# A graph attention layer: ScalarE makes the norm's root, takes the transposed sums and makes the scaled values

## The edit

VectorE's `make_u` (one product over 16 tiles and a spread of the gain, per head) becomes sixteen scaled copies and a spread on ScalarE. GpSimd's power becomes a logarithm and an exponential on ScalarE. ScalarE copies the transposed sums from their bank into `sums_s`, and VectorE adds to that copy; the bank is released by ScalarE's copy. The first preparations stand at tiles 29 to 32 (27 to 30), VectorE's statistics and what follows them two tiles later, and the order of ScalarE's work in a batch is changed.

```diff
@@ -799,7 +799,7 @@
         for k in range(G_END):
             behind[n * NT + 1 + k].append(("end", n - 1, k))
     for i in range(G_TR // 2):
-        behind[27 + i] += [("prep", 2 * i), ("prep", 2 * i + 1)]
+        behind[29 + i] += [("prep", 2 * i), ("prep", 2 * i + 1)]
     for i in range(G_PJ // 2):
         behind[37 + i] += [("prep", G_TR + 2 * i), ("prep", G_TR + 2 * i + 1)]
     behind[46].append(("prep", MEAN))
...
@@ -1014,20 +1018,13 @@
         @block.gpsimd
         def _(pool):
             pool.memset(ident[:], 0.0).then_inc(pool_step, 1)
-            pool.memset(half_neg[:], -0.5).then_inc(pool_step, 1)
+            pool.memset(eps_c[:], EPS).then_inc(pool_step, 1)
             pool.memset(ones[:], 1.0).then_inc(const_ready, 1)
             pool.memset(ones_h[:], 1.0).then_inc(const_ready, 1)
             pool.wait_ge(pool_step, 2)
             pool.affine_select(out=ident[:], in_=ident[:], compare_op=ALU.not_equal, fill=1.0, base=0,
                                pattern=[[-1, P]], channel_multiplier=1).then_inc(const_ready, 1)
             for b in range(B):
-
-                pool.wait_ge(mv_ready, b + 1)
-                pool.sem_inc(waited, 1)
-                nc.gpsimd.tensor_scalar(var_eps[:], mv[:, :, 1], EPS, None, ALU.add).then_inc(pool_step, 1)
-                pool.wait_ge(pool_step, b + 3)
-                nc.gpsimd.tensor_tensor(rstd[:], var_eps[:], half_neg[:], ALU.pow).then_inc(rstd_ready, 1)
-
                 pool.wait_ge(dmax_ready, b + 1)
                 pool.sem_inc(waited, 1)
                 nc.gpsimd.partition_all_reduce(top[:], dmax[:], P, RMAX).then_inc(top_ready, 1)
...
@@ -1035,6 +1032,13 @@
         @block.scalar
         def _(act):
             nc.scalar.preload_act_table_set("natural_log_exp_and_others")
+
+            def make_rstd(b):
+
+                act.wait_ge(mv_ready, b + 1)
+                nc.scalar.activation(log_var[:], mv[:, :, 1], ACT.Ln, bias=eps_c[:, 0:1]).then_inc(log_ready, 1)
+                act.wait_ge(log_ready, b + 1)
+                nc.scalar.activation(rstd[:], log_var[:], ACT.Exp, scale=-0.5).then_inc(rstd_ready, 1)
 
             def make_h(b):
 
...
@@ -1092,6 +1096,23 @@
                 act.wait_ge(p_used, PB + (b * NH + n + 1) * NT)
                 nc.scalar.activation(den_s[:, n % 2, :], den[:, n % 2, :], ACT.Copy).then_inc(den_copied, 1)
 
+            def take_sums(b, n, bank, begin=False):
+
+                act.wait_ge(end_ready, (b * NH + n) * G_END + 1)
+                if not begin:
+                    act.wait_ge(y_step, b * NH + n)
+                sums = pj[:, bank, :].rearrange("p (k c z) -> p c k z", k=TK, c=4)[:, :, :, 0]
+                nc.scalar.activation(sums_s[:].rearrange("p (c k) -> p c k", c=4), sums, ACT.Copy).then_inc(sums_taken, 1)
+
+            def make_u(b, hd):
+
+                act.wait_ge(gq_ready, b + 1)
+                cols = slice(hd * D, (hd + 1) * D)
+                for t in range(NT):
+                    nc.scalar.activation(u[:, t, cols], hv[:, t, cols], ACT.Copy, scale=g[:, hd, t:t + 1])
+                gain = g[:, hd, :].rearrange("p (t z) -> p t z", z=1)
+                nc.scalar.activation(g32[:, :, hd, :], gain.broadcast_to([P, NT, 32]), ACT.Copy).then_inc(u_ready[hd], 1)
+
             def exp_neg(b, n):
 
                 act.wait_ge(y_step, b * NH + n + 1)
...
@@ -1109,25 +1130,39 @@
 
                 if not first:
                     copy_den(b - 1, 3)
+                make_u(b, 3)
+                if not first:
+                    take_sums(b - 1, 3, at[("end", -1, 0)])
                     exp_neg(b - 1, 3)
                 copy_den(b, 0)
+                take_sums(b, 0, at[("end", 0, 0)], first)
+                if nxt:
+                    make_rstd(b + 1)
+                exp_neg(b, 0)
                 if nxt:
                     make_h(b + 1)
-                exp_neg(b, 0)
                 move(0, G_TR)
                 if nxt:
                     sum_h(b + 1)
                 copy_den(b, 1)
+                take_sums(b, 1, at[("end", 1, 0)])
                 exp_neg(b, 1)
                 move(G_TR, G_TR + G_PJ)
                 move(MEAN, MEAN + 1)
                 copy_den(b, 2)
+                take_sums(b, 2, at[("end", 2, 0)])
                 if nxt:
                     make_r(b + 1)
                     make_gq(b + 1)
+                    make_u(b + 1, 0)
+                move(ROWS, ROWS + 1)
                 exp_neg(b, 2)
-                move(ROWS, ROWS + 1)
-
+                if nxt:
+                    make_u(b + 1, 1)
+                    make_u(b + 1, 2)
+
+            act.wait_ge(pool_step, 2)
+            make_rstd(0)
             make_h(0)
             for k in range(G_TR):
                 move_group(0, k, k % 2)
...
@@ -1169,14 +1207,6 @@
                 dve.wait_ge(top_ready, b + 1)
                 nc.vector.tensor_scalar(top_g[:], top[:], -ALPHA, None, ALU.mult)
                 nc.vector.tensor_scalar(top_q[:], top[:], ALPHA - 1.0, None, ALU.mult).then_inc(tops_scaled, 1)
-
-            def make_u(b, hd):
-
-                dve.wait_ge(gq_ready, b + 1)
-                cols = slice(hd * D, (hd + 1) * D)
-                gain = g[:, hd, :].rearrange("p (t z) -> p t z", z=1)
-                nc.vector.tensor_tensor(u[:, :, cols], hv[:, :, cols], gain.broadcast_to([P, NT, D]), ALU.mult)
-                nc.vector.tensor_copy(g32[:, :, hd, :], gain.broadcast_to([P, NT, 32])).then_inc(u_ready[hd], 1)
 
             def weigh(b, n, jt):
 
...
@@ -1197,11 +1227,9 @@
             def finish_sums(b, n, banks):
 
                 m = b * NH + n
-                dve.wait_ge(end_ready, m * G_END + 1)
-                sums = pj[:, banks[0], :].rearrange("p (k c z) -> p c k z", k=TK, c=4)[:, :, :, 0]
-                nc.vector.tensor_tensor(den_c[:].rearrange("p (c k) -> p c k", c=4), sums,
-                                        lone_c[:].rearrange("p (c k) -> p c k", c=4), ALU.add).then_inc(end_free, 1)
-                dve.wait_ge(end_free, m * G_END + 1)
+                dve.wait_ge(sums_taken, m + 1)
+                nc.vector.tensor_tensor(den_c[:], sums_s[:], lone_c[:], ALU.add).then_inc(den_added, 1)
+                dve.wait_ge(den_added, m + 1)
                 nc.vector.reciprocal(rz[:], den_c[:]).then_inc(den_ready, 1)
                 dve.wait_ge(den_ready, m + 1)
                 for half in range(2):
...
@@ -1210,7 +1238,7 @@
                     nc.vector.tensor_tensor(y[:, :, half * DH:(half + 1) * DH].rearrange("p (c k) d -> p c k d", c=4),
                                             pj[:, banks[1 + half], :].rearrange("p (k c d) -> p c k d", k=TK, c=4),
                                             scale.broadcast_to([P, 4, TK, DH]), ALU.mult).then_inc(end_free, 1)
-                dve.wait_ge(end_free, (m + 1) * G_END)
+                dve.wait_ge(end_free, 2 * (m + 1))
                 dve.sem_inc(y_step, 1)
 
             def finish_elu(b, n):
...
@@ -1227,6 +1255,7 @@
                 at = bank_of(first, nxt)
                 if not first:
                     dve.wait_ge(p_ready, b * TB)
+                dve.wait_ge(gq_ready, b + 1)
                 nc.vector.tensor_copy(q[:], q_next[:]).then_inc(q_taken, 1)
                 dve.wait_ge(q_taken, b + 1)
                 for n in range(NH):
...
@@ -1242,32 +1271,24 @@
                                 finish_sums(bb, nn, [at[("end", n - 1, k)] for k in range(G_END)])
                             if jt == (12 if n == 1 else 10):
                                 finish_elu(bb, nn)
-                        if i == 3:
-                            make_u(b, 3)
                         if i == 6:
                             dve.wait_ge(prep_free, (b + 1) * G_PREP)
                             if not first:
                                 dve.wait_ge(num_copied, 2 * b * NH)
                             nc.vector.tensor_copy(mean_c[:], mean_next[:]).then_inc(mean_kept, 1)
                         if nxt:
-                            if 5 <= i < 5 + NT:
-                                if (i - 5) % (NT // X_IN) == 0:
-                                    dve.wait_ge(x_in[(i - 5) * X_IN // NT], 16 * b + 16)
-                                stats_of(i - 5)
-                            if i == 20:
+                            if 7 <= i < 7 + NT:
+                                if (i - 7) % (NT // X_IN) == 0:
+                                    dve.wait_ge(x_in[(i - 7) * X_IN // NT], 16 * b + 16)
+                                stats_of(i - 7)
+                            if i == 22:
                                 aggregate(b + 1)
-                            if i == 22:
+                            if i == 24:
                                 make_shift(b + 1)
                             if i == 48:
                                 take_d(b + 1)
                             if i == 50:
                                 scale_top(b + 1)
-                            if i == 53:
```

(24 more changed lines are left out.)

## The program it belongs to

```python
q = (h @ W).reshape(B, N, H, D)                  # H = 4 heads, D = 64
e_src = einsum('bnhd,d->bnh', q, a[:D]); e_dst = einsum('bnhd,d->bnh', q, a[D:])
e = e_src[:, :, None, :] + e_dst[:, None, :, :]
e = where(e >= 0, e, ALPHA * e)                  # ALPHA = 0.2
attn = softmax(where(adj > 0, e, NEG_INF), axis=2)
out = elu(einsum('bijh,bjhd->bihd', attn, q))
```

## Baseline

| | |
|---|---|
| time, median of 3 (lowest to highest) | 4736.44 us (4734.8 to 4736.84) |
| the profiled execution: time, span | 4736.21 us, 4734.3 us |
| granted TensorE clock over the span | 0.984 of full speed |
| busy: PE, DVE, ACT, POOL | 4494.7, 3819.5, 2219.9, 1461.7 us |
| second layer, `weigh` on VectorE | 512 of 2347 ns, 1185.8 us |
| second layer, `b_num` and `b_den` on TensorE | 995.9 and 535.4 us |

### Its profile

One profiled execution on the slowest core, in us unless ns is written; L12 is line 12 of the kernel. 1 busy time (PEld: TensorE's weight loads), 2 busy tenths in 40 slices (PEclk: granted clock), 3 DMA queues, 4 the chain that ended last, 5 costly groups with the idle time before them and its releaser, 6 DMA issues. The chain is left out here.

```text
span 4734.3 us, 65259 instructions
## 1 busy us (share of the span) xinstructions
PE 4494.7 (95%) x25648; PEld 1624.4 (34%) x25648; DVE 3819.5 (81%) x4355; ACT 2219.9 (47%) x3330; POOL 1461.7 (31%) x709
## 2 busy tenths in 40 slices
PE   6999999999999999999999999589999999999999
PEld 3334234334334333333333333323333232333322
DVE  7776886886886886887887778588887989888798
ACT  6675585585585576576567567211112121121210
POOL 2454455355455455445445446100000000000000
PEclk9999999999999999999999999799999999999999
DMA  7001101021021021020120020222120212212011
GB/s 271 20 8 45 42 21 45 7 57 45 1 63 45 1 63 27 18 63 16 29 63 16 12 63 1 74 72 72 28 72 19 72 41 59 67 29 77 19 55 28
DMA packets 243983, 216.09 MB, mean 46 GB/s; under 512 B 140896, under 2 KB 212960, under 8 KB 237536
## 3 DMA queue, kind: packets, MB, share of 16 engines
q1 hardware_dynamic: 243680, 211.92, 15.5%
HBM read 123.54 MB, written 38.01 MB: 34 GB/s over the span
## 5 line engine op out<-in xcount | busy, mean ns | idle before, releaser
L284 POOL TENSOR_TENSOR a_both<-a_e 128x1024 f32<-128x1024 f32 x512 | 1216.5, 2376 | 1526.3 <-ACT a_e L348 959.4
L348 ACT ACTIVATE a_e<-a_e 128x1024 f32<-128x1024 f32 x1024 | 1081.9, 1057 | 930.8 <-DVE a_e L466 892.8
L466 DVE SCALAR_TENSOR_TENSOR a_e<-a_sc,a_limit 128x1024 f32<-128x1024 f32 x1024 | 1203.3, 1217 | 151.2 <-PE a_sc L684 148.9
L1184 DVE SCALAR_TENSOR_TENSOR b_p<-b_r,b_q,b_mask 128x2048 f32<-128x2048 f32 x512 | 1185.8, 2347 | 151.1 <-PE b_den L1385 146.3
L1381 PE MATMUL b_num<-b_p,b_u 128*32 128x512 f32 x8192 | 995.9, 605 | 10.3 <-DVE b_p L1184 10.3
L694 PE MATMUL a_num<-a_e,a_v 128*64 128x512 f32 x4096 | 991.8, 605 | 7.1 <-DVE a_part L474 7.1
L683 PE MATMUL a_sc<-a_q_st,a_kh_st 128*128 128x512 f16 x2048 | 779.1, 380 | 38.5 <-DVE a_e L466 31.9
L684 PE MATMUL a_sc<-a_q_st,a_kl_st 128*128 128x512 f16 x2048 | 776.2, 379 | 0.0
L704 PE MATMUL a_den<-a_both,a_ones 128*64 128x512 f32 x2048 | 530.2, 596 | 33.7 <-POOL a_both L284 33.3
L1385 PE MATMUL b_den<-b_p,b_g 128*32 128x512 f32 x4096 | 535.4, 596 | 0.0
L1381 PEld LDWEIGHTS b_num<-b_p,b_u 128*32 128x32 f32 x8192 | 244.3, 111 | 570.1 <-issue 562.9
(11 more groups left out here) (127 smaller groups left out, 3071.6 us busy)
## 6 DMA issues: line engine op xcount, KB each, us to landing
b_r<-s_rows SPq DMA_DIRECT2D x32, 1024.0 KB, 6.4
a_kh_st<-a_k_hi SPq DMA_DIRECT2D x128, 128.0 KB, 2.3
a_kl_st<-a_k_lo SPq DMA_DIRECT2D x128, 128.0 KB, 2.3
a_xr<-x SPq DMA_DIRECT2D x8, 2048.0 KB, 15.2
b_hv<-x SPq DMA_DIRECT2D x32, 512.0 KB, 5.9
b_xr<-x SPq DMA_DIRECT2D x32, 512.0 KB, 4.2
out<-b_xr SPq DMA_DIRECT2D x32, 512.0 KB, 3.9
a_h<-x SPq DMA_DIRECT2D x7, 2048.0 KB, 8.6
```

Source lines behind the costliest of these rows:

```text
L284: nc.gpsimd.tensor_tensor(both[:], e[:, s, :, :], e[:, s + 1, :, :], ALU.add).then_inc(both_ready, 1)
L348: nc.scalar.activation(slot, slot, ACT.Exp, scale=float(D) ** -0.5).then_inc(p_ready, 1)
L466: nc.vector.scalar_tensor_tensor(e[:, jt % (2 * JC), :, :], sc[:, 2 * (jt % 2):2 * (jt % 2) + 2, :], -EDGE, spread(limit[:, jt % NT, ib * ...
L1184: nc.vector.scalar_tensor_tensor(p[:, jt % PB, :], r[:, n, :], q[:, n, jt:jt + 1], mask[:, jt, :], ALU.max, ALU.mult).then_inc(p_ready, 1)
```

## Measured

Faster: a run takes 1.6% less time than it did.

The changed kernel takes 4662.02 us (median, 4660.97 to 4662.8) against 4736.64 us: a ratio of 0.9843, 95% interval 0.9831 to 0.9856, so 74.6 us less. The profiled execution has a span of 4660.9 us and a granted clock of 0.991.

The account below looks back on a forecast made before the run. TensorE paces most of a batch, VectorE a 108.9 us stretch. Ceiling 7.4 + 4.0 = 11.4 us a batch, 8.5 taken: 60 us over seven passages, plus 2 at the start, gives 4674 us, range 4648 to 4708.

Parts of the forecast that it names:

- The discount: Second layer, between batches: of a possible 11.4 us a batch only 8.5 us taken, as a stall on copied numerators stays.
- ScalarE's price: Scaled values on ScalarE: 0.31 to 0.4 us per 64-column piece, about 6 us a head and 24 us a batch.
- The sum: TensorE's idle 7.4 us plus 4.0 us of lost clock a batch, cut to 8.5: 60 us, and 2 at the start.
- The step that weighed VectorE's 6.6 us a batch: Last quarter of a batch to tile 22 of the next: scaled values leave VectorE, four products and four spreads, 6.6 us.
- The step that put a ceiling and a discount: Between batches: at most 11.4 us a batch, 80 us over seven passages; 8.5 us a batch taken, so 60 us.
- the wait on the copied numerators: After tile 3: numerators still copied by VectorE stall and keep part of the 11.4 us gain, leaving 8.5 us a batch.
- The step on the root: Behind the held bank, VectorE waited 3.9 us for GpSimd's power; ScalarE would make the root in about 0.6 us.
- The other side: ScalarE's in-order queue: 6 us of scaled values delay sums and x reload, 4 us a batch, about 4765 us; slower 0.06.

## Looking back

### Why the prediction was right

The forecast was 4674 us with a range of 4648 to 4708; measured were 4662.0, against 4736.6 before. The direction, the place and the mechanism held: TensorE's idle time in the stretch where VectorE falls behind, and the clock lost with it, went nearly whole. The discount and ScalarE's price were mis-sized, and the root was given too little weight. The sum took TensorE's idle time and lost clock as one ceiling and did not split them among the three moves, so the split, which it did not work out, could not spoil it.

**The cause.** TensorE sets the pace of the second layer as long as VectorE has weights ready for it; VectorE may be at most four tiles ahead. From the last quarter of a batch to tile 22 of the next VectorE could not keep up, and TensorE starved. Three things used up the lead there, and the change takes away all three: VectorE's work on the scaled values, the bank held until VectorE had read the sums, and the late root. The traces of before and after show the whole: in 1200 us in the middle of the layer TensorE was busy for 1155.7 us at a granted clock of 0.97, and is busy for 1193.0 us at 1.00; a batch went from 208.2 to 198.1 us. TensorE's waits, 3290 to 4520 us, before and after:

```profile
PE b_pj L1353 <- DVE b_den_c L1202: 44.6, 18, 3.8
```

```profile
PE b_num L1402 <- DVE b_p L1214: 7.0, 12, 0.9
```

**What each part was worth.** Runs of the changed kernel with some moves undone (the changed order of the work was kept in all). The fourth column is TensorE's waits for VectorE, at the bank and for weights, from 3290 to 4520 us:

| scaled values on | sums taken by | root made by | TensorE's waits, us | time, us |
|---|---|---|---|---|
| VectorE | VectorE | GpSimd | 53.1 | 4743.35 |
| ScalarE | VectorE | GpSimd | 35.4 | 4709.31 |
| VectorE | VectorE | ScalarE | 39.0 | 4719.57 |
| ScalarE | VectorE | ScalarE | 20.3 | 4684.79 |
| VectorE | ScalarE | ScalarE | 24.2 | 4691.29 |
| ScalarE | ScalarE | GpSimd | 36.3 | 4711.25 |
| ScalarE | ScalarE | ScalarE | 7.0 | 4662.02 |

In order of these waits the rows are in order of time, and the kernel before fits among them (44.6 us of waits, 4736.6 us). Between the first and the last row the waits fall by 46.1 us over six batches and the time by 81.3 us over all; the rest lies outside these waits, in the batches outside the window and in the lower clock that follows a wait.

The scaled values gave 34.0 us as the first move and 29.3 as the last, and 34.8 between (4719.57 less 4684.79): some 30 us however the rest stands. The root and the sums gave the other 47.3 us (4709.31 less 4662.02), and they depend on each other. The root gave 23.8 or 24.5 us with the bank still held (with the scaled values on VectorE or on ScalarE), and 49.2 us with the bank free. ScalarE's taking of the sums gave nothing while the root was late (4709.31 without it, 4711.25 with it); with the root early it gave 22.8 us, or 28.3 with the scaled values on VectorE. So no single move is the main cause: of the 81.3 us between the first and the last row, about 34 are work taken off VectorE and 47 are two waits one behind the other: TensorE's at the held bank behind tile 19, and VectorE's for the root behind tile 24. The changed order itself cost 6.8 us (4743.35 against 4736.6 before), which leaves the measured 74.6.

**Why the two waits are a pair.** With both there, TensorE stands at tile 19 until VectorE has weighed tile 22 and read the bank. That gives VectorE back a lead of three tiles, which covers its wait for the root: all of it before (24.4 us in 6 batches, and TensorE waited for no weights), part of it in the changed order. There, with the scaled values alone moved, TensorE waited 20.4 us at the bank and 15.0 us for weights, 35.4 in all. With the bank free but the root late, TensorE runs on and uses the lead, and the wait for the root reaches it: with the root alone put back, VectorE waited 36.0 us for it in 6 batches and TensorE 36.3 us, all for weights. The wait had only changed its place, 35.4 against 36.3 us, which is why freeing the bank gave nothing there.

**The step that weighed VectorE's 6.6 us a batch.** It was counted as coming off the stretch where TensorE waits. Measured: over the eight batches 52.6 us of products and spreads left VectorE (39.1 + 13.5), and the time fell by 29 to 34. What it took away is a second wait at the held bank, behind tile 3, which the prediction did not name; it named the one of 3.75 us behind tile 19. Before, the wait behind tile 3 is 3.30 us:

```profile
3517.82 1.11 PE L1353 MATMUL b_pj<-b_ident,b_num_s 128*128 128x128 f32 x4 [3.30 <-DVE b_den_c L1202]
```

With all three moves undone and the order kept, it is there too, and the matmuls behind it run in part at the lower clock (granted 0.65 on average from 3519.7 to 3521 us, 0.58 to 3524 us):

```profile
3519.67 0.77 PE L1359 MATMUL b_pj<-b_ident,b_num_s 128*128 128x128 f32 x4 [3.26 <-DVE b_den_c L1207]
3520.37 3.45 PE L1387 MATMUL b_num<-b_p,b_u 128*32 128x512 f32 x16
```

With the scaled values alone moved, TensorE no longer waits there, and the clock is 1.00 from 3512 to 3524 us. An estimate from such rows in seven batches: waits of 3.26 us, and on average 1.5 us by which the transposes and the 16 matmuls behind each exceed 0.66 and 1.92 us, make 33 us, where 34.0 were measured. VectorE's freed time beyond that did not reach TensorE: with this move alone VectorE still waited 36.1 us for the root and TensorE 20.4 us at the bank behind tile 19, so part of the freed time went into those; with all moves made TensorE itself is the limit, with 196.9 of 198.1 us.

**The step that put a ceiling and a discount.** The ceiling was TensorE's idle time and its lost clock, 11.4 us a batch, and 2.9 us of it was left out for the wait on the copied numerators. No such wait appears after: from 3276 to 4660 us TensorE waits 7.0 us for weights and once, for 0.8 us, for ScalarE. Nor was there one before, where its waits from 3291 us on were 47.6 us at the held bank and the same 0.8 us. The term had no row behind it. The six middle batches gained 10.1 us each, not 8.5. The seven batches up to the last gained 69.6 us where 60 were forecast; that is nearly the whole miss of 12 us.

**The step on the root.** It was named only as a wait of VectorE's behind the held bank, with 3.9 us. It is a cause of its own, because GpSimd begins the power 7.0 us after the variance is there: undone alone it cost 49.2 us, 7.0 us in each of seven batches, more than the others undone alone (29.3 and 22.8). Of these 7.0, VectorE's wait is 6.0 (36.0 in 6 batches); behind each of the seven TensorE's first 16 matmuls took 3.60 to 3.64 us against 1.89, at the lower of its two levels (1.2 and 2.4 GHz; the granted clock from 3574.5 to 3578.2 us, behind one of them, is 0.50). The Trainium skill, TensorE: Matmul & The Clock Gate, under "What's actually happening", says that the clock is either full or half and falls when the engine stands idle; the rows here agree, 3.64 being nearly twice 1.89 after an idle time of 5.29 us.

**The price on ScalarE.** A piece of 64 columns was put at 0.31 to 0.4 us, and measures 0.335. Sixteen of them start faster than one ends, though: 3.93 us for the sixteen of a head, not 5.4 (16 x 0.335), so a batch costs ScalarE 18.5 us more and not 24.

**The other side.** The rival was that the scaled values, ahead of the last head's sums in ScalarE's queue, would hold up these sums and the reload of x. Neither shows: TensorE waits nowhere for ScalarE's copy of the sums after, and VectorE's wait for the reloaded x is 8.1 us in all, as before.

### What to carry to other kernels

Count how far a fast engine may run ahead of a slow one, and look for every place where that lead is used up in one stretch: extra work, a bank held by a later read, a small result fetched from a third engine. Such waits cover one another, so a move that measures nothing alone may be worth more once its neighbour is gone (here nothing, then 22.8 us), and the total is capped by the slow engine's idle time and lost clock, which can be read from the trace ahead of any edit (here 11.4 us a batch, of which 10.1 came). A tiny operation on an engine that does little else is to be priced by when its result comes, not by its duration.

### What the runs showed of the hardware

GpSimd, used for two kinds of work in turn, paid for each turn. Before, the power (0.28 + 2.96 us) alternated with the reduction over partitions, and the power began 7.0 us after its input; the reduction began 6.0 us after its own (3450.38 to 3456.42 us). Its sequencer (POOLq) shows 30 changes of its pool configuration. Before, at the power and at the reduction:

```profile
L1027 POOLq MODIFY_POOL_CONFIG  x14: 11/11/11, 3145.5 to 4394.8; - x14
```

```profile
L1033 POOLq MODIFY_POOL_CONFIG  x16: 11/11/11, 3072.2 to 4491.9; - x16
```

After, at the reduction; and a later reduction on the timeline:

```profile
L1030 POOLq MODIFY_POOL_CONFIG  x2: 11/11/11, 3068.9 to 3068.9; - x2
```

```profile
3431.81 0.27 DVE L1203 TENSOR_REDUCE b_dmax<-b_sd 128x4 f32<-128x64 f32 x1
3432.29 0.37 POOL L1030 PARTITION_ALL_REDUCE b_top<-b_dmax  x1 [197.41 <-DVE b_dmax L1203]
```

After, with the power gone, there are two changes, at the first reduction, and a later reduction begins 0.2 us after its input (3432.08 to 3432.29). The Trainium skill, GPSIMD Engine Reference, section 2.1 Instruction dispatch, puts the first call of a freshly loaded kernel at about 6 us (5.95 measured there), with nothing in the profile to show it; the 6.0 us of the reduction agree, and the 7.0 us of the power are a microsecond longer. That a load of code is the reason is not shown in these rows; they show that the delay and the changed configuration come at every turn between the two kinds, and that both are gone where there is no turn.
